# Layer norms of a gated cross-attention model: the power -1/2 of the variances in two operations a half, in place of one

## The chip, the cores and the metric

The kernel runs on one core of one Trainium2 chip. The time is that of a whole execution on the device, in microseconds (us); it is given as the median of several executions. The profiled execution has a span, from its first to its last instruction, and a time of its own, which is a little longer than the span.

The names of the engines: PE is the matrix engine (PEld its weight loads), DVE the vector engine, ACT the scalar engine, POOL the GpSimd engine, SP the engine that issues most transfers. Each works through its own instructions in order and waits on semaphores for the others.

## What is computed

Two blocks over 2 x 512 tokens of 128 numbers. Each adds a gated cross-attention and a gated feed-forward step to `x`, and each of the four steps reads a layer norm of `x`:

```python
def _layernorm(x, axis=-1, eps=1e-05):
    m = jnp.mean(x, axis=axis, keepdims=True)
    v = jnp.var(x, axis=axis, keepdims=True)
    return (x - m) / jnp.sqrt(v + eps)
...
x = x + jnp.tanh(g_xattn[0]) * _L0_xattn_ref(_layernorm(x, axis=-1), ctx_768, ...)
x = x + jnp.tanh(g_ffn[0]) * _L0_ffn_ref(_layernorm(x, axis=-1), ...)
x = x + jnp.tanh(g_xattn[1]) * _L1_xattn_ref(_layernorm(x, axis=-1), ctx_768, ...)
x = x + jnp.tanh(g_ffn[1]) * _L1_ffn_ref(_layernorm(x, axis=-1), ...)
```

The first attention has 16 heads and 32 keys, the first feed-forward step sends each token to one of 8 experts, the second attention works with ternary weights and codes of 8 bits, and the last step with blocks of 16 numbers in codes of 4 bits.

## The kernel before

The 1024 tokens stand as T = 8 tiles of 128 tokens, a token in each partition, in `xs`; tiles 0 to 3 are half 0 and tiles 4 to 7 half 1 (B = 2 halves of HT = 4 tiles). There is no scheduler: each engine has its list of instructions, written out by hand, with waits on counting semaphores between them.

A layer norm `l` (0 to 3) of a half goes like this. DVE takes the sums of each tile (line 1080, `st`), turns them into mean and variance (line 1085, `mv`) and adds the epsilon for the four tiles of the half in one operation (line 1087, `ve`, 128x4). POOL raises `ve` to the power -1/2 (line 301, the function `rstd`, `rs`, 128x4, one column for each tile). Then each tile is normalised: on DVE in one operation (line 1103, subtract and multiply), or on ACT in two, first the mean off (line 449 or 504), then the scale (line 453 or 509). Which engine takes which tile differs between the four layer norms:

- layer norm 0: DVE takes all eight tiles. PE transposes a half when its four tiles are there (line 631). Ahead of the transposes of half 0 PE has 22 matmuls on zeros (line 664).
- layer norm 1: DVE takes tiles 0 to 5, ACT tiles 6 and 7. PE transposes each half; between them stands one filler matmul (line 647).
- layer norm 2: ACT scales all eight. For half 1 two of the means are taken off by DVE. Beside that DVE takes the largest absolute value: of half 0 from the normalised tiles, of half 1 from the tiles without mean, times `rs` (line 1426, which needs the four columns). The result goes to PE (line 654, a transpose for the maximum over the partitions), ahead of the transposes of half 1.
- layer norm 3: DVE takes tiles 0, 1, 4, 5 and ACT 2, 3, 6, 7. DVE then takes the largest value of each block of the half (line 1131, `xam`), which needs all four tiles.

On POOL the order is: powers of layer norm 0, the eight subtractions of the first attention (line 312), powers of layer norm 1, the indirect transfers of the experts, two operations on the expert's results, powers of layer norm 2 and of half 0 of layer norm 3, one part of the scaling of half 0 (line 346), the power of half 1, and the rest of the last step (lines 351 to 377).

Of the kernel before, what the change touches and what calls it, by code (L numbers as in the profile page):

```python
# [16 lines left out]
ALU = mybir.AluOpType  # L17
# [4 lines left out]
B, N, D = 2, 512, 128  # L22
M, DC = 32, 96
T = B * N // P
HT = T // B
# [63 lines left out]
def build(nc, x, pk_a, pk_c, pk_h, pk_l, pk_f, moe_w1x, moe_w2, out):  # L89
# [7 lines left out]
    with ExitStack() as ctx:  # L97
        def sb(name, shape, dt=F32):
            return ctx.enter_context(nc.sbuf_tensor(name, shape, dt))

        def sem(name):
            return ctx.enter_context(nc.semaphore(name))
# [25 lines left out]
        ve, rs, mhalf = sb("ve", [P, T]), sb("rs", [P, T]), sb("mhalf", [P, HT])  # L128
# [108 lines left out]
        s = {n: sem(n) for n in names}  # L237
# [56 lines left out]
        def _(pool):  # L294
# [3 lines left out]

            def rstd(l, b):
                pool.wait_ge(s["var_ready"], B * l + b + 1)  # L300
                nc.gpsimd.tensor_tensor(rs[:, b * HT:(b + 1) * HT], ve[:, b * HT:(b + 1) * HT], mhalf[:],  # L301
                                        ALU.pow).then_inc(s["rstd_ready"], 1)

            for b in range(B):
                rstd(0, b)
# [74 lines left out]
        def _(act):  # L380
# [22 lines left out]
            for i in range(T + 2):  # L403
# [10 lines left out]
                if 1 <= i <= T:  # L414
                    t = i - 1
# [5 lines left out]
                if i >= 2:  # L421
                    t = i - 2
# [23 lines left out]
            def ln_rows(l, rows, s_rstd, done):  # L446
                dst = xn[:]
                for t in rows:
                    nc.scalar.activation(dst[:, t, :], xs[:, t, :], ACT.Identity, bias=negm[:, t:t + 1]).then_inc(s["xm_ready"], 1)  # L449
                act.wait_ge(s["rstd_ready"], s_rstd)  # L450
                for n, t in enumerate(rows):
                    act.wait_ge(s["xm_ready"], done + n + 1)
                    nc.scalar.activation(dst[:, t, :], dst[:, t, :], ACT.Copy, scale=rs[:, t:t + 1]).then_inc(s["xn1_ready"], 1)

# [42 lines left out]
            for b in range(B):  # L497
                act.wait_ge(s["negm_ready"], b + 2)
                if b == 0:
                    ln_rows(2, range(HT), s_rstd=2 * B + 1, done=len(LN1_ACT))  # L500
                    continue
                for t in range(HT, T):
                    if t not in LN2_DVE:
                        nc.scalar.activation(xc[:, t, :], xs[:, t, :], ACT.Identity, bias=negm[:, t:t + 1]).then_inc(s["xm_ready"], 1)
                act.wait_ge(s["rstd_ready"], 2 * B + 2)
                act.wait_ge(s["xn_ready"], T + len(LN1_DVE) + len(LN2_DVE))
                act.wait_ge(s["xm_ready"], len(LN1_ACT) + T - len(LN2_DVE))
                for t in range(HT, T):
                    nc.scalar.activation(xn[:, t, :], xc[:, t, :], ACT.Copy, scale=rs[:, t:t + 1]).then_inc(s["xn1_ready"], 1)

            act.wait_ge(s["text_inv"], 1)
# [83 lines left out]
            for i in range(T + 2):  # L595
# [16 lines left out]
                if i >= 2:  # L612
                    t = i - 2
# [445 lines left out]
        def _(dve):  # L1059
# [9 lines left out]
            def link(ins):  # L1069

                dve.wait_ge(s["dve_chain"], mark(ins))
# [26 lines left out]

            def ln_norm(l, b, rows=None):
                dst = xn[:]  # L1100
                dve.wait_ge(s["rstd_ready"], B * l + b + 1)
                for t in rows or range(b * HT, (b + 1) * HT):
                    v.tensor_scalar(dst[:, t, 0:D], xs[:, t, :], mv[:, t, 0:1], rs[:, t:t + 1], ALU.subtract,
                                    ALU.mult).then_inc(s["xn_ready"], 1)

# [37 lines left out]
            for i in range(T + 3):  # L1143
# [15 lines left out]
                if i >= 3:  # L1159
                    t = i - 3  # L1160
# [261 lines left out]
            dve.wait_ge(s["xn_ready"], T + len(LN1_DVE) + len(LN2_DVE))  # L1422
            dve.wait_ge(s["xm_ready"], len(LN1_ACT) + T - len(LN2_DVE))
            link(absmax(cmax[:], xc[:, tiles(1), :]))
            dve.wait_ge(s["rstd_ready"], 2 * B + 2)
            link(v.tensor_tensor(xmax[:, 1:1 + HT], cmax[:], rs[:, tiles(1)], ALU.mult))
            v.tensor_reduce(am[:, 3:4], xmax[:], AX, ALU.max).then_inc(s["gmax_in"], 1)
            site(3, P, 2).then_inc(s["text_inv"], 1)
# [313 lines left out]
```

## Time and profile before

| | before |
|---|---|
| median of three runs | 182.51 us (180.69 to 183.54) |
| the profiled execution | 182.94 us, span 181.1 us |
| PE busy | 158.5 us, 88% of the span |
| DVE busy | 132.0 us, 73% |
| ACT busy | 87.5 us, 48% |
| POOL busy | 67.5 us, 37% |
| chain that ended last: PE, DVE, ACT, DMA, POOL | 54%, 23%, 6%, 6%, 4% |
| line 301, all eight | 8.3 us, mean 1031 ns |
| TensorE's mean granted clock | 0.972 of 2.4 GHz |

Busy times are sums over the whole span; PE's hold many fillers that do no work of the model. What a change in one place is worth can only be read from the instructions around that place: who waits there, and for how long. The chain is followed back from the last instruction, at each step to what released it.

### The profile page before, as it was taken

What the parts mean: (1) busy time and instruction counts of PE and PEld (TensorE: products, weight loads), DVE (VectorE), ACT (ScalarE), POOL (GpSimd) and SP (SyncE); (2) the same over time, 40 slices, a digit from 0 to 9 for tenths busy, and PEclk for the clock granted to TensorE, in tenths of its full rate; (3) what the DMA queues carried; (4) which work ended last, traced back from release to release, by engine and by line L of the source; (5) the groups of instructions that cost most, each with busy time, mean ns of one, the idle gap of its engine ahead of it and who ended that gap; (6) DMA issues with size and microseconds to landing.
All of it is one profiled execution on the core that took longest, in us unless ns stands there. A gap on an engine that the chain in (4) does not pass through costs nothing.

```text
span 181.1 us, 3312 instructions
## 1 busy us (share of the span) xinstructions
PE 158.5 (88%) x1021; PEld 110.8 (61%) x1021; DVE 132.0 (73%) x455; ACT 87.5 (48%) x218; POOL 67.5 (37%) x75
## 2 busy tenths in 40 slices
PE   7999999999999899999999298898869758859784
PEld 5754777767748798999994145642225234336653
DVE  0684488989878488884829844547989787968982
ACT  3027876686735333334300813231896537456651
POOL 0224464002104777777704300000002453759670
PEclk9999999999999999999999858999999978999999
DMA  6999600000205877787140000000000000000112
GB/s 181 381 349 322 175 0 2 5 0 0 116 0 157 244 197 217 197 191 209 43 132 2 2 0 0 4 0 0 2 0 0 0 4 2 0 0 0 29 29 58
DMA packets 8656, 14.71 MB, mean 81 GB/s; under 512 B 944, under 2 KB 4144, under 8 KB 8512
## 3 DMA queue, kind: packets, MB, share of 16 engines
q1 hardware_dynamic: 7696, 12.44, 22.7%
q0 software_dynamic: 800, 1.64, 3.3%
q10 hardware_dynamic: 144, 0.43, 0.8%
q8 instruction: 8, 0.13, 0.3%
q14 instruction: 8, 0.07, 0.2%
HBM read 12.15 MB, written 2.36 MB: 80 GB/s over the span
## 4 chain that ended last, share of the span: by engine, by line
PE 54%; DVE 23%; ACT 6%; DMA 6%; issue 5%; POOL 4%; SPq 0%; DVEq 0%; ACTq 0%; POOLq 0%
PE bank L647 8%; PE bank L834 6%; PE bank L845 6%; PE bank L718 4%; PE bank L1022 3%; PE bank L694 3%; PE bank L1002 2%; DVE st L1080 2%; DMA xs<-in_x 2%; DVE hmax L1509 2%; DMA h1T<-y_tokens 2%; PE bank L745 2%; PE bank L736 2%; PE bank L708 2%; PE bank L818 2%
## 5 line engine op out<-in xcount | busy, mean ns | idle before, releaser
L647 PE MATMUL bank<-ph 128*128 128x512 f16 x139 | 37.0, 394 | 1.3 <-DVE xup L1139 0.9
L301 POOL TENSOR_TENSOR rs<-ve,mhalf 128x4 f32<-128x4 f32 x8 | 8.3, 1031 | 62.3 <-DVE ve L1087 62.2
L647 PEld LDWEIGHTS bank<-ph 128*128 128x128 f16 x139 | 13.5, 103 | 14.9 <-issue 2.8
L318 POOL DMA_INDIRECT xg<-x_tokens,idx x13 | 13.6, 1046 | 14.1 <-DVE idx L1283 10.4
L845 PE MATMUL bank<-w,hT 128*128 x120 | 16.2, 278 | 1.0 <-issue 1.0
L834 PE MATMUL bank<-xgT,w1t 128*128 128x128 f32 x120 | 16.2, 278 | 0.0
L845 PEld LDWEIGHTS bank<-w,hT 128*128 128x128 f32 x120 | 14.6, 191 | 1.5 <-issue 1.5
L834 PEld LDWEIGHTS bank<-xgT,w1t 128*128 128x128 f32 x120 | 14.6, 192 | 0.1
L331 POOL DMA_INDIRECT y_tokens<-xg,tok_of x12 | 12.6, 1049 | 3.7 <-issue 3.1
L1312 DVE TENSOR_SCALAR hT<-bank,w1t 128x128 f32<-128x128 f32 x30 | 9.1, 345 | 6.3 <-PE bank L834 6.3
L386 ACT ACTIVATE xgT<-bank 128x128 f32<-128x128 f32 x15 | 4.2, 277 | 19.4 <-PE bank L826 16.7
L312 POOL TENSOR_TENSOR sd<-h1T,mx 128x512 f32<-128x512 f32 x8 | 9.3, 1169 | 9.2 <-DVE mx L1149 9.2
L1080 DVE BATCH_NORM_STATS2 st<-xs 128x6 f32<-128x128 f32 x32 | 7.2, 281 | 5.2 <-DMA xs<-in_x 4.9
L386 ACT ACTIVATE h1T<-bank 128x512 f32<-128x512 f32 (+1 forms) x12 | 6.3, 525 | 9.3 <-PE bank L991 5.9
L1002 PE MATMUL bank<-wuT,h1T 128*128 128x352 f32 x16 | 7.3, 540 | 3.9 <-DVE sd L1660 3.9
L494 ACT ACTIVATE hT<-bank,w1t 128x128 f32<-128x128 f32 x30 | 9.3, 365 | 1.6 <-PE bank L834 1.6
L1149 DVE TENSOR_REDUCE mx<-h1T 128x16 f32<-128x512 f32 x8 | 5.5, 685 | 5.6 <-ACT h1T L386 5.6
L449 ACT ACTIVATE xn<-xs,negm 128x128 f32<-128x128 f32 x10 | 3.3, 390 | 12.3 <-DVE negm L1097 12.3
L664 PE MATMUL bank<-blank 128*128 128x256 f16 x56 | 8.2, 308 | 1.0 <-POOL blank L296 1.0
L694 PE MATMUL bank<-kbd,qT 128*128 128x512 f32 x16 | 8.2, 605 | 0.1
L718 PE MATMUL bank<-vx,exT 128*128 128x36 f32 x64 | 8.1, 273 | 0.0
L999 PE MATMUL bank<-wgT,h1T 128*128 128x352 f32 x16 | 7.1, 528 | 1.0 <-ACT h1T L386 1.0
(284 smaller groups left out, 372.6 us busy)
## 6 DMA issues: line engine op xcount, KB each, us to landing
w1t<-in_moe_w1x SPq DMA_DIRECT2D x15, 322.0 KB, 4.1
pl<-in_pk_l SPq DMA_DIRECT2D x1, 1284.5 KB, 8.8
pf<-in_pk_f SPq DMA_DIRECT2D x1, 560.0 KB, 9.6
xs<-in_x SPq DMA_DIRECT2D x2, 256.0 KB, 4.4
y_tokens<-blank SPq DMA_DIRECT2D x1, 512.0 KB, 10.7
x_tokens<-xn SPq DMA_DIRECT2D x2, 256.0 KB, 2.0
h1T<-y_tokens SPq DMA_DIRECT2D x2, 256.0 KB, 3.4
pa<-in_pk_a ACTq DMA_DIRECT2D x1, 420.0 KB, 3.5
```

What stands on the lines that cost most here:

```text
L312: nc.gpsimd.tensor_tensor(sd[:, k], scores[:, k], spread(mx[:, k, :], M), ALU.subtract).then_inc(s["s_shifted"], 1)
L318: nc.gpsimd.indirect_dma_start(out=xg[:, t, :], out_offset=None, in_=x_tokens, in_offset=bass.IndirectOffsetOnAxis(ap=idx[:, t:t + 1], axi ...
L331: nc.gpsimd.indirect_dma_start(out=y_tokens, out_offset=bass.IndirectOffsetOnAxis(ap=tok_of[:, t:t + 1], axis=0), in_=xg[:, t, :], in_offs ...
L386: return nc.scalar.activation(dst, src, ACT.Copy)
L494: nc.scalar.activation(hT[:, t % 2, c, :], bank[t % 2][:, c * P:(c + 1) * P], ACT.Relu, bias=w1t[:, t, HID + D + c:HID + D + c + 1]).then_ ...
L647: nc.tensor.matmul(bank[k][:].rearrange("p (a b) -> p a b", b=P), HF("ones"), HF("ones").unsqueeze(1).broadcast_to([P, 4, P]), start=True, ...
L694: nc.tensor.matmul(bank[i % 2][:], tok(qT, i), kbd[:, i // HT].rearrange("p h m -> p (h m)"), start=True, stop=True).then_inc(s["s_psum"], 1)
L718: mm = nc.tensor.matmul(bank[4 + t % 2][:, c * VW:(c + 1) * VW], tok(exT[:, t % 2], c), vx[:, t // HT, c, :], start=True, stop=True)
L834: mm = nc.tensor.matmul(out[:, c * P:(c + 1) * P], w1t[:, t, c * P:(c + 1) * P], xgT[:, t, :], start=True, stop=True)
L845: mm = nc.tensor.matmul(bank[2 + t % 2][:, 0:D], hT[:, t % 2, c, :], w2[:, bass.ds(e, 1), c, :].rearrange("p a d -> p (a d)"), start=(c == ...
L1002: nc.tensor.matmul(bank[2 * k + 1][:, 0:I4], tok(xqT, t), wuT[:], start=True, stop=True).then_inc(s["gu_psum"], 1)
L1080: v.bn_stats(st[:, t, :], xs[:, t, :]).then_inc(s["bn_done"], 1)
```

## The change

`rstd` issues two powers of two columns each, the first for tiles 0 and 1 of the half, the second for tiles 2 and 3, in place of one of four. Each counts the semaphore `rstd_ready` up by one, so this counts sixteen and not eight. Every reader of `rs` waits for the pair that its tile is in: `ln_norm` on DVE, `ln_rows` and the scales of layer norm 2 on ACT. Line 1426 waits for all of its half. Nothing else changes; the line of the power is now 302.

```diff
--- before.py
+++ after.py
@@ -298,8 +298,8 @@
 
             def rstd(l, b):
                 pool.wait_ge(s["var_ready"], B * l + b + 1)
-                nc.gpsimd.tensor_tensor(rs[:, b * HT:(b + 1) * HT], ve[:, b * HT:(b + 1) * HT], mhalf[:],
-                                        ALU.pow).then_inc(s["rstd_ready"], 1)
+                for t in range(b * HT, (b + 1) * HT, 2):
+                    nc.gpsimd.tensor_tensor(rs[:, t:t + 2], ve[:, t:t + 2], mhalf[:, 0:2], ALU.pow).then_inc(s["rstd_ready"], 1)
 
             for b in range(B):
                 rstd(0, b)
@@ -447,8 +447,8 @@
                 dst = xn[:]
                 for t in rows:
                     nc.scalar.activation(dst[:, t, :], xs[:, t, :], ACT.Identity, bias=negm[:, t:t + 1]).then_inc(s["xm_ready"], 1)
-                act.wait_ge(s["rstd_ready"], s_rstd)
                 for n, t in enumerate(rows):
+                    act.wait_ge(s["rstd_ready"], 2 * (s_rstd - 1) + t % HT // 2 + 1)
                     act.wait_ge(s["xm_ready"], done + n + 1)
                     nc.scalar.activation(dst[:, t, :], dst[:, t, :], ACT.Copy, scale=rs[:, t:t + 1]).then_inc(s["xn1_ready"], 1)
 
@@ -502,10 +502,10 @@
                 for t in range(HT, T):
                     if t not in LN2_DVE:
                         nc.scalar.activation(xc[:, t, :], xs[:, t, :], ACT.Identity, bias=negm[:, t:t + 1]).then_inc(s["xm_ready"], 1)
-                act.wait_ge(s["rstd_ready"], 2 * B + 2)
                 act.wait_ge(s["xn_ready"], T + len(LN1_DVE) + len(LN2_DVE))
                 act.wait_ge(s["xm_ready"], len(LN1_ACT) + T - len(LN2_DVE))
                 for t in range(HT, T):
+                    act.wait_ge(s["rstd_ready"], 4 * B + 2 + t % HT // 2 + 1)
                     nc.scalar.activation(xn[:, t, :], xc[:, t, :], ACT.Copy, scale=rs[:, t:t + 1]).then_inc(s["xn1_ready"], 1)
 
             act.wait_ge(s["text_inv"], 1)
@@ -1098,8 +1098,8 @@
 
             def ln_norm(l, b, rows=None):
                 dst = xn[:]
-                dve.wait_ge(s["rstd_ready"], B * l + b + 1)
                 for t in rows or range(b * HT, (b + 1) * HT):
+                    dve.wait_ge(s["rstd_ready"], 2 * (B * l + b) + t % HT // 2 + 1)
                     v.tensor_scalar(dst[:, t, 0:D], xs[:, t, :], mv[:, t, 0:1], rs[:, t:t + 1], ALU.subtract,
                                     ALU.mult).then_inc(s["xn_ready"], 1)
 
@@ -1422,7 +1422,7 @@
             dve.wait_ge(s["xn_ready"], T + len(LN1_DVE) + len(LN2_DVE))
             dve.wait_ge(s["xm_ready"], len(LN1_ACT) + T - len(LN2_DVE))
             link(absmax(cmax[:], xc[:, tiles(1), :]))
-            dve.wait_ge(s["rstd_ready"], 2 * B + 2)
+            dve.wait_ge(s["rstd_ready"], 4 * B + 4)
             link(v.tensor_tensor(xmax[:, 1:1 + HT], cmax[:], rs[:, tiles(1)], ALU.mult))
             v.tensor_reduce(am[:, 3:4], xmax[:], AX, ALU.max).then_inc(s["gmax_in"], 1)
             site(3, P, 2).then_inc(s["text_inv"], 1)
```

POOL, at the start of the program: the powers of layer norm 0 and the subtractions of the attention behind them (`mhalf` holds the exponent).

```order
-L301 ISA
-L301 TENSOR_TENSOR rs<-ve,mhalf 128x4 [waits var_ready,mhalf_set]
-L301 TENSOR_TENSOR rs<-ve,mhalf 128x4 [waits var_ready]
+L302 ISA
+L302 TENSOR_TENSOR rs<-ve,mhalf 128x2 [waits var_ready,mhalf_set]
+L302 TENSOR_TENSOR rs<-ve,mhalf 128x2
+L302 TENSOR_TENSOR rs<-ve,mhalf 128x2 [waits var_ready]
+L302 TENSOR_TENSOR rs<-ve,mhalf 128x2
 L312 TENSOR_TENSOR sd<-h1T,mx 128x512 [waits max_ready] x2
```

Two powers have become four; only the first of a half waits for DVE's `ve`.

ACT, in layer norm 2: the means off (lines 449 and 504; `oN` holds tiles without mean) and the scales (lines 453 and 509).

```order
 L449 ACTIVATE xn<-xs,negm 128x128 [waits negm_ready]
 L449 ACTIVATE xn<-xs,negm 128x128 x3
-L453 ACTIVATE xn<-xn,rs 128x128 [waits xm_ready,rstd_ready]
-L453 ACTIVATE xn<-xn,rs 128x128 [waits xm_ready] x3
+L453 ACTIVATE xn<-xn,rs 128x128 [waits xm_ready,rstd_ready] x4
 L504 ACTIVATE oN<-xs,negm 128x128 [waits negm_ready]
 L504 ACTIVATE oN<-xs,negm 128x128
-L509 ACTIVATE xn<-oN,rs 128x128 [waits xm_ready,xn_ready,rstd_ready]
-L509 ACTIVATE xn<-oN,rs 128x128 x3
+L509 ACTIVATE xn<-oN,rs 128x128 [waits rstd_ready,xm_ready,xn_ready]
+L509 ACTIVATE xn<-oN,rs 128x128 [waits rstd_ready] x3
```

The order is the same; each scale now has a wait for its pair of `rs`.

DVE, in layer norm 1: the last rows of the statistics and the six tiles that DVE normalises.

```order
 L1087 TENSOR_SCALAR ve<-mv 128x4 [waits aggr_done]
 L1097 TENSOR_SCALAR negm<-mv 128x4
-L1103 TENSOR_SCALAR xn<-xs,mv,rs 128x128 [waits rstd_ready]
-L1103 TENSOR_SCALAR xn<-xs,mv,rs 128x128 x3
-L1103 TENSOR_SCALAR xn<-xs,mv,rs 128x128 [waits rstd_ready]
-L1103 TENSOR_SCALAR xn<-xs,mv,rs 128x128
+L1103 TENSOR_SCALAR xn<-xs,mv,rs 128x128 [waits rstd_ready] x6
 L1220 TENSOR_TENSOR wtot<-bank,pc 128x7 [waits wtot_psum]
```

Here too the operations keep their places; tiles 1 to 3 and 5 have a wait of their own now.

## Rows read from the trace of the kernel before

**Rows 1.** The chain that ended last, in order of time: start, duration, what

```profile
6.45 1.03 POOL rs L301
```

**Rows 2.** All instructions of line 301 of the kernel before

```profile
L301 POOL TENSOR_TENSOR rs<-ve,mhalf x8: 1006/1018/1106, 6.5 to 143.4; 128x4 f32<-128x4 f32 x8
```

**Rows 3.** Timeline, layer norm 0: start, duration, engine, line, instruction, [idle before <-releaser]

```profile
5.86 2.57 PE L664 MATMUL bank<-blank 128*128 128x256 f16 x22
...
6.45 1.02 POOL L301 TENSOR_TENSOR rs<-ve,mhalf 128x4 f32<-128x4 f32 x1 [5.49 <-DVE ve L1087]
7.51 1.12 DVE L1103 TENSOR_SCALAR xn<-xs,mv,rs 128x128 f32<-128x128 f32 x4 [1.21 <-POOL rs L301]
...
8.69 0.66 PE L631 MATMUL bank<-pc,xn 128*128 128x128 f32 x4 [0.26 <-DVE xn L1103]
...
11.95 1.12 DVE L1103 TENSOR_SCALAR xn<-xs,mv,rs 128x128 f32<-128x128 f32 x4 [0.45 <-POOL rs L301]
...
14.56 0.69 DVE L1149 TENSOR_REDUCE mx<-h1T 128x16 f32<-128x512 f32 x1 [0.78 <-ACT h1T L386]
```

**Rows 4.** Timeline, layer norm 1

```profile
44.91 1.85 DVE L1103 TENSOR_SCALAR xn<-xs,mv,rs 128x128 f32<-128x128 f32 x6
...
46.16 0.69 ACT L453 ACTIVATE xn<-xn,rs 128x128 f32<-128x128 f32 x2 [0.42 <-POOL rs L301]
...
46.96 0.42 PEld L631 LDWEIGHTS bank<-pc,xn 128*128 128x128 f32 x4 [0.34 <-DVE xn L1103]
```

**Rows 5.** Timeline, layer norm 2

```profile
99.15 1.04 POOL L301 TENSOR_TENSOR rs<-ve,mhalf 128x4 f32<-128x4 f32 x1 [1.85 <-DVE ve L1087]
...
100.36 1.26 ACT L453 ACTIVATE xn<-xn,rs 128x128 f32<-128x128 f32 x4
...
101.64 1.05 POOL L301 TENSOR_TENSOR rs<-ve,mhalf 128x4 f32<-128x4 f32 x1 [1.44 <-DVE ve L1087]
101.66 0.69 ACT L504 ACTIVATE oN<-xs,negm 128x128 f32<-128x128 f32 x2
...
102.72 1.28 ACT L509 ACTIVATE xn<-oN,rs 128x128 f32<-128x128 f32 x4 [0.36 <-POOL rs L301]
103.36 0.17 DVE L1426 TENSOR_TENSOR xmax<-cmax,rs 128x4 f32<-128x4 f32 x1
...
103.77 0.18 PEld L654 LDWEIGHTS bank<-pc,am 128*128 128x128 f32 x1 [1.62 <-DVE am L1427]
...
104.05 0.71 PEld L631 LDWEIGHTS bank<-pc,xn 128*128 128x128 f32 x4
```

**Rows 6.** Timeline, layer norm 3

```profile
139.13 1.01 POOL L301 TENSOR_TENSOR rs<-ve,mhalf 128x4 f32<-128x4 f32 x1 [36.45 <-DVE ve L1087]
...
140.17 0.69 ACT L453 ACTIVATE xn<-xn,rs 128x128 f32<-128x128 f32 x2 [0.32 <-POOL rs L301]
...
140.97 0.69 DVE L1131 TENSOR_REDUCE xam<-xn 128x32 f32<-128x512 f32 x1
...
143.37 1.01 POOL L301 TENSOR_TENSOR rs<-ve,mhalf 128x4 f32<-128x4 f32 x1
...
144.59 0.72 POOL L351 TENSOR_TENSOR oT<-oN,qT 128x256 f32<-128x256 f32 x1 [0.21 <-ACT qT L558]
```

**Rows 7.** POOL's additions by line and shape: count, busy us, mean ns, idle

```profile
L375 POOL TENSOR_TENSOR w1t<-sd,w1t 128x352 f32<-128x352 f32 x6 | 5.6, 927 | 4.2 <-ACT w1t L558 4.2
...
L375 POOL TENSOR_TENSOR w1t<-sd,w1t 128x176 f32<-128x176 f32 x1 | 0.6, 552 | 0.0
```

**Rows 8.** Timeline, two operations of line 346 on POOL, the first alone, then both

```profile
148.68 0.62 POOL L346 TENSOR_TENSOR oN<-xn,xinv 128x256 f32<-128x256 f32 x1 [1.74 <-DVE xinv L1565]
...
148.68 1.20 POOL L346 TENSOR_TENSOR oN<-xn,xinv 128x256 f32<-128x256 f32 x2 [1.74 <-DVE xinv L1565]
```

**Rows 9.** Timeline of PE behind layer norm 2

```profile
104.95 3.62 PE L647 MATMUL bank<-ph 128*128 128x512 f16 x8
```

**Rows 10.** Stretch: us, each engine's busy (count), PE clock, DMA share, GB/s

```profile
103.80:106.00 2.20, 2.20 (x8) 1.45 (x9) 1.48 (x6) 0.97 (x2) 0.00 (x0) 0.50 0.02 4
```


## The prediction

> **What bounds the kernel now.** I read first the chain of waits that ended last, and looked for line 301 in it. The chain passes through the power operation once only, for half 0 of layer norm 0 [rows 1]; the seven others do not stand on it. Then I read line 301 alone: eight operations of 128x4, all between 1006 and 1106 ns, median 1018 [rows 2]. Last I read the timeline around each of the eight, to see who reads `rs`, whether that reader stood waiting, and what the next engine was waiting for. The reader is to see in [rows 3 to 6] that a result of `rs` which comes earlier is worth something only where the engine behind the reader is free earlier too, and that a result which comes later costs only what is more than the slack.
>
> **What the change adds and moves.** Each 128x4 power becomes two of 128x2, one behind the other on POOL. Call d the duration of the first and e the time by which the second ends later than the single operation ended. Tiles 0, 1 of a half are released 1.02 - d earlier, tiles 2, 3 are released e later. No DMA and no other instruction moves; the readers get one wait for each tile. Waits that are already met cost nothing here: on ACT the four operations of line 453, each with a wait, took 1.26 us and the four of line 509, of which only the first waits, 1.28 [rows 5].
>
> **The price of a 128x2 power.** The trace has none, so I bound it. From below: if all the time went by elements, d = 0.51 and e = 0. From above: if all of it were spent once for an instruction, d = 1.02 and e is nearly 1.0. The nearest rows on what POOL pays once are the additions of line 375: 927 ns for 352 elements a partition and 552 ns for half of them, so 2 x 552 - 927 = 177 ns do not depend on the size [rows 7]. An addition goes through four elements in (927 - 552) / 176 x 4 = 9 ns; the power needs 1018 - 177 = 841 ns more than the fixed part for its four columns, so nearly all of its time is the power's own arithmetic, and I take it to go by columns: d = 177 + 841 / 2 = 598 ns, or 0.60 us. For two independent operations in a row the trace has line 346: one took 0.62 us, the two 1.20 together [rows 8], an overlap of 0.04. So the pair takes 2 x 0.60 - 0.04 = 1.16 us and e = 1.16 - 1.02 = 0.14. That four columns are worked one after the other, and not side by side, is my choice; the first rival takes the other end.
>
> By the Trainium skill, page GPSIMD Engine Reference, section 2.1 (Instruction dispatch), the call of an instruction costs tens of cycles; at that page's 1.2 GHz, 50 cycles would be an estimated 0.04 us in place of my 0.177, e would be about 0, and the sum below would come to -0.31 in place of -0.17. No row here shows that dispatch by itself.
>
> **Place by place, with d = 0.60 and e = 0.14.**
>
> Layer 0, half 0 [rows 3]. DVE waits for `rs` until 7.51, 0.04 us after POOL's end. With the change tile 0 starts at 6.45 + 0.60 + 0.04 = 7.09. The four operations step by (1.12 - 0.34) / 3 = 0.26 us (the last one takes 0.34), so tile 2 could start at 7.61; its scale is there at 6.45 + 1.16 + 0.04 = 7.65. DVE ends at 7.65 + 0.26 + 0.34 = 8.25, not at 8.63: 0.38 earlier. But PE cannot use all of it: its 22 matmuls on `blank` stand ahead of the transposes and end at 5.86 + 2.57 = 8.43, and its idle time before the transposes is 0.26 us. Gain 0.26; behind it the queries, the scores and the loop over the tiles follow from PE's order and move along.
>
> Layer 0, half 1: DVE waits 0.45 us for it, but the scores of tiles 0 to 3 need only half 0, and DVE's next critical step waits 0.78 us for ACT after the work on this half (the wait of line 1149) [rows 3]. Nothing, either way, as long as the pair ends less than 0.78 us later.
>
> Layer 1, half 0: DVE turns to it at 44.91 without a wait, as its own queue lets it. Nothing. Layer 1, half 1 [rows 4]: ACT scales tiles 6 and 7, both in the second pair, so they come 0.14 later than 46.16, and end at 46.99 in place of 46.85. PE loads for these transposes at 46.96, behind a filler matmul; ACT's end plus 0.04 is 46.89, so 0.07 us is slack. Loss 0.07. DVE's tiles 4 and 5 come from the first pair and no longer wait, which PE can't use, since it waits for tiles 6 and 7.
>
> Layer 2, half 0 [rows 5]: ACT is still subtracting means when `rs` ends at 100.19; it reads tile 2 at about 100.36 + 0.58 = 100.94, far behind 100.37. Nothing. Layer 2, half 1: ACT waits 0.36 us before line 509. With the change the scale is there at 101.64 + 0.60 + 0.04 = 102.28; ACT's own line 504 ends at 102.35, so it starts at about 102.38, not 102.72, and ends at 103.66. The transposes cannot use 0.34 of that: PE has to load for the reduction of line 654 at 103.77 first, which comes from DVE and doesn't move. They load at 104.05; the least step to them is the 0.18 us that a load takes there, so at most 0.10 is to be had. I take half, gain 0.05. DVE's line 1426 needs all four columns at 103.36; they are there at 102.84.
>
> Layer 3, half 0 [rows 6]: DVE takes tiles 0 and 1, and starts them when its own queue lets it. ACT takes tiles 2 and 3 from the second pair: it waits until 140.17 now, 140.31 then, and ends at 141.00 in place of 140.86. DVE's maximum of line 1131 starts at 140.97 and needs both; 140.86 + 0.04 leaves a slack of 0.07. Loss 0.07. Layer 3, half 1: the pair ends at 144.53; POOL's next operation waits for ACT until 144.59. Nothing.
>
> **The sum**: -0.26 + 0.07 - 0.05 + 0.07 = -0.17 us. Against the profiled execution (182.94 us, span 181.1) that gives 182.77. That execution is 0.43 us above the median of the three timed runs, 182.51, so for a median I forecast 182.51 - 0.17 = 182.3 us. The three runs lie between 180.69 and 183.54, so a gain of this size drowns in them; about 2% (3.65 us) is what a measurement of this kernel tells from no change.
>
> **The rivals.**
>
> *Slower: the power costs the same for two columns as for four.* Then d = 1.02, and with the overlap e = 0.98. Layer 0, half 0: tile 2 starts at 7.51 + 0.98 = 8.49 in place of 8.03, cost 0.46. Layer 1, half 1: 0.98 - 0.07 = 0.91. Layer 2, half 0: ACT meets tile 2 some 0.27 later and ends at 101.89, when DVE turns to it anyway, nothing. Layer 2, half 1: line 1426 waits until 101.64 + 2.02 + 0.04 = 103.70, cost 0.34, and ACT's tiles 2 and 3 come 0.40 later; 0.37 between them. Layer 3, half 0: 0.98 - 0.07 = 0.91; half 1 delays POOL's rounding by 0.8, in front of a later wait of POOL's own that is longer (1.74 us) [rows 8]. Together 2.65 us: 185.6 against the profiled time, 185.2 against the median. For it: all eight take the same time and none has another size, so nothing in the trace excludes it. Against it: 0.84 us would have to be spent on starting a routine, nearly five times what an addition spends. It decides from the point where the two losses of e - 0.07 eat the gains of 0.31, at e = 0.225, so a pair of more than 1.24 us. By the Trainium skill, GPSIMD Engine Reference, section 7 (Performance pitfalls for Q7 kernels), a dependent chain of fp32 operations pays 4 cycles a link, and an unroll into four or more independent accumulators hides it: a routine that works four columns side by side would lose just that with two, and this rival is what comes of it; one that works them in turn would lose nothing.
>
> *Half and half*: 0.51 us once and 0.13 for a column, d = 0.77, e = 0.47. Then -0.05, +0.40, -0.05 and +0.40 at the four places: +0.70, so 183.2 against the median.
>
> *The clock.* PE's granted clock is 0.50 from 103.8 on [rows 10], that is 1.2 GHz, and PE then goes through eight fillers in 3.62 us [rows 9] before the first matmul of the text projection. If an earlier start there gave it 2.4 GHz sooner, up to half of that, 1.8 us, would fall away: 180.7. Against it: PE's wait before 103.77 comes from DVE's chain, which the change does not shorten.
>
> **How the numbers follow.** Columns in turn 0.57; half and half 0.20; all paid once 0.18; the clock 0.05. The predicted time is that of the first, 182.3 us. Its own range is given by the scatter of a median of such runs, about 181.2 to 183.4. The middle case reaches from 183.2 to some 184.4, and I put the upper end there; left out are the larger part of the rival with 0.18 and the clock. Faster by over 2% would need 3.65 us, which no case gives: 0.02 for scatter. Slower by over 2% would need the slow rival (2.65 us) and a microsecond of scatter: 0.05. Within 2%: 0.93.
>
> **What would show it.** Right: line 302 shows sixteen operations of about 0.6 us; DVE's first normalisation starts near 7.1 and PE's idle time before its first transposes is gone; ACT's scales in layers 1 and 3 start 0.1 to 0.2 us later against their `ve` than before. Wrong: operations of about 1 us, with DVE waiting a second time between tiles 1 and 2, and ACT's waits in layers 1 and 3 grown by nearly a microsecond; or a stage far from any layer norm that has changed its length.

## The result and the profile after

The changed kernel is slower: 183.17 us median of 20 runs (181.40 to 184.22) against 182.09 for the kernel before in 20 runs (180.46 to 183.54), ratio 1.0057 with a 95% interval of [1.0029, 1.0085], or +1.04 us [+0.53, +1.55]. Run once more beside the experiments it gave 1.0084 [1.0043, 1.0124]. The forecast was 182.3 us and a gain of 0.17. Ratios and intervals leave out the runs that lie over 1.5% above the fastest of their kernel.

The profiled execution of the changed kernel has a span of 180.1 us, a microsecond *less* than that of before (181.1). That comes from the matrix engine's clock in one stretch and not from the change: from 148 to 152 us the granted clock was 0.65 in the execution before and 1.00 in the one after. Two later profiles of kernels with splits have it low there too (0.69 in e_l1, 0.57 in e_l13). First before, then after (stretch, then busy time and count for PE, PEld, DVE, ACT, POOL, then the clock, DMA share and GB/s):

```profile
148.00:152.00 4.00, 4.00 (x11) 2.43 (x10) 2.14 (x8) 1.75 (x5) 1.20 (x2) 0.65 0.01 4
```

```profile
148.00:152.00 4.00, 3.42 (x12) 1.99 (x12) 3.45 (x11) 2.62 (x7) 1.56 (x3) 1.00 0.02 4
```

From PE's first gate matmul to its first down matmul (L999 to L1022) this makes 15.5 us before and 14.0 after. So two profiled executions can't be compared by their spans; what the change did is read from places, against the instruction that begins each.

Line 302 of the changed kernel, all sixteen, against [rows 2], and who waited for it:

```profile
L302 POOL TENSOR_TENSOR rs<-ve,mhalf x16: 684/699/805, 6.5 to 144.5; 128x2 f32<-128x2 f32 x16
...
  ACT xn L453: 1.6, 2
  DVE xn L1103: 0.9, 1
```

A power of two columns takes 0.70 us, not 0.60, and ACT's waits for `rs` in line 453 have become 1.6 us in two places (0.42 and 0.32 before, [rows 4, 6]). The timeline of the changed kernel around the places where `rs` is waited for, to be read against [rows 3 to 6]:

```profile
6.46 1.38 POOL L302 TENSOR_TENSOR rs<-ve,mhalf 128x2 f32<-128x2 f32 x2 [5.49 <-DVE ve L1087]
7.20 1.28 DVE L1103 TENSOR_SCALAR xn<-xs,mv,rs 128x128 f32<-128x128 f32 x4 [0.89 <-POOL rs L302]
...
8.53 0.66 PE L631 MATMUL bank<-pc,xn 128*128 128x128 f32 x4
...
44.87 1.56 POOL L302 TENSOR_TENSOR rs<-ve,mhalf 128x2 f32<-128x2 f32 x2 [0.69 <-DVE ve L1087]
...
46.02 0.63 PE L631 MATMUL bank<-pc,xn 128*128 128x128 f32 x4
...
46.46 0.69 ACT L453 ACTIVATE xn<-xn,rs 128x128 f32<-128x128 f32 x2 [0.87 <-POOL rs L302]
...
47.26 0.43 PEld L631 LDWEIGHTS bank<-pc,xn 128*128 128x128 f32 x4 [0.79 <-issue]
47.30 0.63 PE L631 MATMUL bank<-pc,xn 128*128 128x128 f32 x4 [0.43 <-ACT xn L453]
...
101.80 1.38 POOL L302 TENSOR_TENSOR rs<-ve,mhalf 128x2 f32<-128x2 f32 x2 [1.10 <-DVE ve L1087]
...
102.64 1.28 ACT L509 ACTIVATE xn<-oN,rs 128x128 f32<-128x128 f32 x4
...
103.52 0.17 DVE L1426 TENSOR_TENSOR xmax<-cmax,rs 128x4 f32<-128x4 f32 x1
...
103.93 0.18 PEld L654 LDWEIGHTS bank<-pc,am 128*128 128x128 f32 x1 [1.61 <-DVE am L1427]
...
103.99 0.87 PEld L631 LDWEIGHTS bank<-pc,xn 128*128 128x128 f32 x4
...
139.22 1.45 POOL L302 TENSOR_TENSOR rs<-ve,mhalf 128x2 f32<-128x2 f32 x2 [36.05 <-DVE ve L1087]
...
140.70 0.69 ACT L453 ACTIVATE xn<-xn,rs 128x128 f32<-128x128 f32 x2 [0.76 <-POOL rs L302]
...
141.50 0.69 DVE L1131 TENSOR_REDUCE xam<-xn 128x32 f32<-128x512 f32 x1 [0.41 <-ACT xn L453]
...
143.90 1.34 POOL L302 TENSOR_TENSOR rs<-ve,mhalf 128x2 f32<-128x2 f32 x2
...
145.20 0.72 POOL L351 TENSOR_TENSOR oT<-oN,qT 128x256 f32<-128x256 f32 x1
145.20 1.01 DVE L1582 TENSOR_TENSOR oT<-oT,qT 128x256 f32<-128x256 f32 x1
```

- Layer norm 0: DVE starts 0.31 us earlier (7.20 for 7.51) and PE 0.16 earlier (8.53 for 8.69). The pair takes 1.38 us, so the second pair of tiles waits again: the four operations of line 1103 take 1.28 us in place of 1.12.
- Layer norm 1, half 1: the pair takes 1.56 us where one operation took 1.11. ACT's two tiles are in the second pair; it waits 0.87 us and PE's second transposes start 1.28 us behind the first (46.02, 47.30). Before it was 0.82, as the first two rows below from the kernel before show. Loss 0.46.
- Layer norm 2, half 1: line 1426 stands 1.72 us behind the power's start, as before. The loads of the transposes come 0.06 us behind that of line 654 in place of 0.28, but the fillers behind them start only 0.05 us nearer.
- Layer norm 3, half 0: from the power to DVE's block maximum it is 2.28 us (139.22, 141.50) in place of 1.84 [rows 6]. Loss 0.44; the maximum now waits 0.41 us for ACT.
- Layer norm 3, half 1: the pair ends so late that POOL's line 351 no longer waits for ACT; it starts 3.70 us behind the block maximum (145.20) in place of 3.62 (144.59) [rows 6]. DVE's line 1582 beside it takes 1.01 us in place of 0.92, the last row below, and PE's first gate matmul (L999) stands 6.63 us behind the block maximum in place of 6.55. Loss 0.08.

```profile
46.17 0.63 PE L631 MATMUL bank<-pc,xn 128*128 128x128 f32 x4
...
46.99 0.63 PE L631 MATMUL bank<-pc,xn 128*128 128x128 f32 x4
...
144.68 0.92 DVE L1582 TENSOR_TENSOR oT<-oT,qT 128x256 f32<-128x256 f32 x1
```

Together -0.16 + 0.46 - 0.05 + 0.44 + 0.08 = +0.77 us on the chain. The interval of the measured loss, 0.53 to 1.55, holds that.

The chain that ended last, which passed through one power before [rows 1], now passes through three, that of layer norm 0 and those of the two places where ACT's tiles are late:

```profile
6.46 1.39 POOL rs L302 x2
...
44.87 1.57 POOL rs L302 x2
...
139.22 1.46 POOL rs L302 x2
```

### The profile page after: what moved, and what is told of

The parts are those of the page before. It is cut to its first block, busy times and chain, and to the rows that moved or that the text cites. A ratio compares the mean times of both kernels' runs of the same rounds, so it can differ in the third digit from the quotient of the medians.

```text
span 180.1 us, 3326 instructions
## 1 busy us (share of the span) xinstructions
PE 156.7 (87%) x1021; PEld 109.9 (61%) x1021; DVE 132.0 (73%) x455; ACT 87.4 (48%) x218; POOL 70.6 (39%) x83
## 4 chain that ended last, share of the span: by engine, by line
PE 45%; DVE 27%; issue 8%; POOL 7%; ACT 6%; DMA 5%; DVEq 0%; ACTq 0%; POOLq 0%
PE bank L647 6%; PE bank L834 5%; PE bank L718 4%; PE bank L845 4%; DVE st L1080 3%; PE bank L1022 3%; POOL y_tokens L331 3%; PE bank L694 3%; POOL rs L302 2%; DMA xs<-in_x 2%; DVE hmax L1509 2%; PE bank L736 2%; PE bank L708 2%; PE bank L1002 2%; DMA h1T<-y_tokens 2%
## 5 line engine op out<-in xcount | busy, mean ns | idle before, releaser
L302 POOL TENSOR_TENSOR rs<-ve,mhalf 128x2 f32<-128x2 f32 x16 | 11.2, 717 | 60.7 <-DVE ve L1087 60.6
L318 POOL DMA_INDIRECT xg<-x_tokens,idx x13 | 13.6, 1045 | 14.1 <-DVE idx L1283 10.4
L1002 PE MATMUL bank<-wuT,h1T 128*128 128x352 f32 x16 | 6.7, 498 | 4.0 <-DVE sd L1660 4.0
L718 PEld LDWEIGHTS bank<-vx,exT 128*128 128x128 f32 x64 | 7.8, 192 | 0.2
```

What stands on the lines that cost most here:

```text
L302: nc.gpsimd.tensor_tensor(rs[:, t:t + 2], ve[:, t:t + 2], mhalf[:, 0:2], ALU.pow).then_inc(s["rstd_ready"], 1)
L318: nc.gpsimd.indirect_dma_start(out=xg[:, t, :], out_offset=None, in_=x_tokens, in_offset=bass.IndirectOffsetOnAxis(ap=idx[:, t:t + 1], axi ...
L718: mm = nc.tensor.matmul(bank[4 + t % 2][:, c * VW:(c + 1) * VW], tok(exT[:, t % 2], c), vx[:, t // HT, c, :], start=True, stop=True)
L1002: nc.tensor.matmul(bank[2 * k + 1][:, 0:I4], tok(xqT, t), wuT[:], start=True, stop=True).then_inc(s["gu_psum"], 1)
```

## The experiments

Each was measured against the kernel before on the same chip, in 6 to 12 runs; the chips differ from one group of experiments to the next. "Clock" in the table is the mean granted clock over the compared runs, of the kernel and of the kernel before beside it; "chain" is what the profile of that kernel shows at the places above, in us: PE's first to second transposes in layer norm 1 less 0.82, the power to the block maximum in layer norm 3 less 1.84, and what belongs to layer 0, layer 2 and half 1 of layer 3.

| kernel | chain | ratio [95%] | in us | clock, before |
|---|---|---|---|---|
| changed, again (e_again) | +0.81 | 1.0084 [1.0043, 1.0124] | +1.5 | 0.980, 0.988 |
| e_waits | 0 | 1.0017 [0.9979, 1.0055] | +0.3 | 0.986, 0.985 |
| e_l0 | 0 | 0.9990 [0.9957, 1.0024] | -0.2 | 0.987, 0.985 |
| e_rest | -0.2 | 1.0000 [0.9960, 1.0040] | 0.0 | 0.984, 0.987 |
| e_l1 | +0.46 | 1.0102 [1.0052, 1.0153] | +1.9 | 0.974, 0.985 |
| e_l3 | +0.44 | 1.0072 [1.0036, 1.0108] | +1.3 | 0.981, 0.985 |
| e_l13 | +0.90 | 1.0084 [1.0053, 1.0116] | +1.5 | 0.980, 0.985 |
| e_l13_fill | +0.90 | 1.0086 [1.0057, 1.0115] | +1.6 | 0.982, 0.985 |
| e_l1_fill | +0.45 | 1.0037 [0.9998, 1.0075] | +0.7 | 0.984, 0.987 |
| e_swap | +0.38 | 1.0051 [1.0024, 1.0079] | +0.9 | 0.983, 0.985 |
| e_shift1 | +0.29 | 1.0039 [1.0011, 1.0068] | +0.7 | 0.985, 0.988 |
| e_idle1 | +0.31 | 1.0033 [0.9998, 1.0068] | +0.6 | 0.984, 0.987 |
| e_shift3 | +0.32 | 1.0036 [1.0007, 1.0064] | +0.7 | 0.985, 0.988 |
| e_four | +2.1 | 1.0175 [1.0131, 1.0219] | +3.2 | 0.975, 0.988 |

**The price of a power (e_price).** The kernel before, with unused operations on POOL in its idle time, each but the last waiting for the one ahead of it (`pb` holds 2.0, `pe_` the exponent). It ran once, for these prices alone.

```diff
+ for n in (1, 2, 3, 4, 5, 8, 16, 32):
+     nc.gpsimd.tensor_tensor(po[:, 0, 0:n], pb[:, 0:n], pe_[:, 0:n], ALU.pow).then_inc(s["mhalf_set"], 1)
+     n_price += 1
+     pool.wait_ge(s["mhalf_set"], n_price)
+ for op in (ALU.add, ALU.mult):
+     for n in (2, 4, 8, 32):
+         nc.gpsimd.tensor_tensor(po[:, 1, 0:n], pb[:, 0:n], pe_[:, 0:n], op).then_inc(s["mhalf_set"], 1)
...
+ for n in range(2):
+     nc.gpsimd.tensor_tensor(po[:, 2 + n, 0:2], pb[:, 0:2], pe_[:, 0:2], ALU.pow).then_inc(s["mhalf_set"], 1)
```

> The kernel before, with powers of 1, 2, 3, 4, 5, 8, 16 and 32 columns, additions and products of 2, 4, 8 and 32, and two independent powers of 2, on POOL while it has nothing to do between layer norms 2 and 3; their results are used nowhere. If a power is a fixed part and a part for each column, through 699 ns for two and 1018 for four: 0.38 + 0.16 n us, so 0.54, 0.70, 0.86, 1.02, 1.18, 1.66, 2.94 and 5.5. If columns are worked in groups of four side by side: the same time for 1 to 4 but for what is fetched, and a step from 4 to 5. If the fixed part belongs to every operation on POOL and not to the power, an addition of two columns costs 0.3 us or more; if it is the power's own, under 0.2.

POOL's groups by shape in this kernel (line, operation, count, busy us, mean ns, idle):

```profile
L350 POOL TENSOR_TENSOR po<-pb,pe_ 128x32 f32<-128x32 f32 x1 | 5.4, 5429 | 0.1
L350 POOL TENSOR_TENSOR po<-pb,pe_ 128x16 f32<-128x16 f32 x1 | 2.9, 2902 | 0.1
...
L350 POOL TENSOR_TENSOR po<-pb,pe_ 128x8 f32<-128x8 f32 x1 | 1.6, 1637 | 0.1
L359 POOL TENSOR_TENSOR po<-pb,pe_ 128x2 f32<-128x2 f32 x2 | 1.4, 697 | 0.1
L350 POOL TENSOR_TENSOR po<-pb,pe_ 128x5 f32<-128x5 f32 x1 | 1.2, 1168 | 0.1
L350 POOL TENSOR_TENSOR po<-pb,pe_ 128x4 f32<-128x4 f32 x1 | 1.1, 1057 | 0.1
L350 POOL TENSOR_TENSOR po<-pb,pe_ 128x3 f32<-128x3 f32 x1 | 0.9, 851 | 0.1
...
L350 POOL TENSOR_TENSOR po<-pb,pe_ 128x2 f32<-128x2 f32 x1 | 0.7, 704 | 0.1
L355 POOL TENSOR_TENSOR po<-pb,pe_ 128x2 f32<-128x2 f32 x2 | 0.6, 322 | 0.2
...
L350 POOL TENSOR_TENSOR po<-pb,pe_ 128x1 f32<-128x1 f32 x1 | 0.5, 547 | 0.0
L355 POOL TENSOR_TENSOR po<-pb,pe_ 128x32 f32<-128x32 f32 x2 | 0.5, 253 | 0.2
L355 POOL TENSOR_TENSOR po<-pb,pe_ 128x8 f32<-128x8 f32 x2 | 0.4, 207 | 0.2
L355 POOL TENSOR_TENSOR po<-pb,pe_ 128x4 f32<-128x4 f32 x2 | 0.4, 203 | 0.2
```

The power is a straight line, (5429 - 547) / 31 = 157 ns a column and 547 - 157 = 390 ns once, and there is no step between four and five. Additions and products of 4, 8 and 32 columns take 203, 207 and 253 ns in all. Those of 2 columns take 322, above the 0.3 us named ahead as the sign that every operation pays the fixed part; each was the first of its kind in the queue, and why it is dearer than one of four columns is not shown. So 200 to 320 of the 390 ns are what other operations pay too, and the rest is the power's own. The two independent powers of two columns (line 359) take 1.37 us together, an overlap of 0.02 to 0.03 us where the forecast had 0.04.

**The waits alone (e_waits).** One operation of four columns, but all readers wait tile by tile.

A table gives the pieces of columns of each half, here one piece everywhere, and `rs_count` the count at which a tile's piece is there.

```diff
- nc.gpsimd.tensor_tensor(rs[:, b * HT:(b + 1) * HT], ve[:, b * HT:(b + 1) * HT], mhalf[:], ALU.pow).then_inc(s["rstd_ready"], 1)
+ for lo, hi in RS_PIECES[l, b]:
+     cols = slice(b * HT + lo, b * HT + hi)
+     nc.gpsimd.tensor_tensor(rs[:, cols], ve[:, cols], mhalf[:, lo:hi], ALU.pow).then_inc(s["rstd_ready"], 1)
...
- act.wait_ge(s["rstd_ready"], s_rstd)
  for n, t in enumerate(rows):
+     act.wait_ge(s["rstd_ready"], rs_count(l, t))
```

> The power stays one operation of four columns; only the readers wait for each tile by itself, as in the changed kernel, so the edit has its waits and not its split. If the lost time comes from the second pair ending later, this runs like the kernel before: ratio 1.000, at most 0.3 us either way. If it comes from the waits that the readers got, it shows the whole loss: ratio 1.0057, +1.0 us.

Ratio 1.0017, an interval that holds both 1.000 and half the loss; the mean clock is that of before, and its profile shows PE's second transposes of layer norm 1 0.83 us behind the first. The waits don't show on the chain.

**Where the splits cost (e_l0, e_l13, e_l1, e_l3, e_rest).** These are e_waits with other entries in that table, keyed by layer norm and half. For e_l13:

```diff
- (1, 1): ((0, 4),)
- (3, 0): ((0, 4),)
+ (1, 1): ((0, 2), (2, 4))
+ (3, 0): ((0, 2), (2, 4))
```

e_l1 has the first of them alone, e_l3 the second alone, e_l0 the two of layer norm 0, and e_rest all but these two.

> Split only in layer norm 0 (both halves), one operation of four columns in layer norms 1 to 3. If the loss sits where ACT's tiles are in the second pair (layers 1 and 3), only the gain of layer 0 is left: PE's first transposes at 8.5 in place of 8.7 and the rest shifted by it, -0.15 us, ratio 0.999. If a split costs wherever it stands (POOL's queue, the waits), about a quarter of the loss: +0.25 us, ratio 1.0014.

> Split only in layer norm 1 half 1 and layer norm 3 half 0, the two places where ACT's two tiles are both in the second pair. If the later second pair is the cause: ACT's scales end some 0.35 us later in both places, PE's second transposes of layer 1 +0.3 to 0.4 us, DVE's block maximum of layer 3 +0.4 us, together +0.8 us, ratio 1.0045. If the loss is spread over all eight splits: a quarter of it, +0.25 us, ratio 1.0014.

> Split only in layer norm 1 half 1. If the later second pair is the whole cause: ACT's scales of tiles 6 and 7 end about 0.4 us later, PE's second transposes with them, +0.4 us, ratio 1.002. If a changed stretch of idle time on PE also lowers its clock behind it, more runs stand at a lower mean clock than before and the loss is larger than the shift that the trace shows at 48 us.

> Split only in layer norm 3 half 0. If the later second pair is the whole cause: DVE's block maximum starts 0.44 us later and the rest with it, ratio 1.0025. If PE's longer idle time there (1.35 us in place of 0.91) lowers its clock in the last step more often, the loss is 0.8 us or more, ratio 1.0045 and up, and more runs show a mean clock of 0.98 and less.

> All splits but those of layer norm 1 half 1 and layer norm 3 half 0. If these two carry the whole loss, time on the chain and clock alike, what is left is the gain of layer norm 0: -0.15 us, ratio 0.999, and mean clocks as before. If the other six also cost something: ratio 1.002 or more.

The two places whose ACT tiles are both in the second pair carry the loss: with both split it is +1.5 us, with all the others split it is 0.0 [-0.7, +0.7]. The gain of layer norm 0 can't be told from nothing. One reason shows in the profiles of e_l0 and e_rest: there PE's 22 matmuls on zeros began at 6.76 and 6.54 us, not at 5.86 [rows 3], because the matmuls on zeros ahead of them took longer, and PE, not DVE, set when the transposes began. Thirteen of those ahead, before and then in e_l0:

```profile
3.77 1.71 PE L664 MATMUL bank<-blank 128*128 128x256 f16 x13
```

```profile
3.77 2.98 PE L677 MATMUL bank<-blank 128*128 128x256 f16 x13
```

This belongs to the execution and not to the split: the 22 begin at 6.28 us in e_waits, which has no split, and at 6.62 in e_again, the second profile of the changed kernel. e_l1 and e_l3 lost more than the 0.46 and 0.44 us that their chains show, and e_l13 a little more than the 0.90. e_l1, with six runs, lost more than e_l13, which holds its split and another, so some of this is scatter. The next runs went after the rest.

**Is it the clock behind PE's idle time? (e_l13_fill, e_l1_fill, e_idle1, e_shift1).** The profile of e_l1 has a low clock behind layer norm 1, where the kernel before has 1.00 (two stretches of e_l1):

```profile
48.00:52.00 4.00, 4.00 (x26) 2.76 (x25) 2.75 (x13) 2.00 (x7) 0.00 (x0) 0.82 0.17 66
52.00:56.00 4.00, 3.89 (x33) 1.58 (x31) 2.06 (x15) 1.28 (x4) 0.00 (x0) 0.75 0.00 0
```

PE's idle time ahead of the second transposes is longer there. e_l13_fill and e_l1_fill put two fillers in it (the first also at layer norm 3), e_shift1 puts the fillers there without a split, and e_idle1 makes PE wait without a split, by one more copy on ACT.

```diff
  transpose_half(1, 6, 0)
- keep_clock(1, 1)
+ keep_clock(3, 1)        # e_l13_fill, e_l1_fill, e_shift1
...
- keep_clock(5, 7)
+ keep_clock(7 if ready == "xup_ready" else 5, 7)        # e_l13_fill
...
+ if l == 1:        # e_idle1, on ACT behind its wait for rs
+     nc.scalar.activation(late[:], pl[:, 0:256], ACT.Copy)
```

> As e_l13 (split in layer norm 1 half 1 and layer norm 3 half 0), with two more filler matmuls on PE at both places, so that PE's idle time there is what it was before. If the part of that loss beyond the 0.85 us seen in the chain came from the clock, it goes: ratio 1.0047, mean clocks as before. If the clock has nothing to do with it, the ratio stays at 1.008.

> As e_l1 (split in layer norm 1 half 1 alone), with two more filler matmuls on PE in the stretch in which it would be idle. If PE's idle time costs the clock: the ratio falls from 1.010 to 1.002 to 1.004, and mean clocks rise to those of before. If it doesn't: 1.007 to 1.010 again.

> The kernel before without any split; in layer norm 1 half 1 ACT does one more copy of 256 columns (used nowhere) after it has `rs` and ahead of its two scales, so that PE stands idle about 0.4 us longer before its second transposes, as with a split there. If longer idle time on PE in that place costs clock behind it, as the profile of e_l1 suggests: some runs with a low clock near 50 us, ratio 1.005 to 1.010. If only the shift counts: 1.002 to 1.004, as with e_shift1, which shifts by as much but keeps PE busy.

> The kernel before without any split, with two more filler matmuls on PE between its two groups of transposes in layer norm 1: PE is never idle longer, but everything behind is about 0.4 us later, as with a split there. If the loss of a split in that place is the shift alone: ratio 1.002 and mean clocks as before (0.985). If a shift of the later stages by itself costs them clock: fewer runs at 0.99, ratio 1.004 to 1.005. If what lost clock was PE's idle time and not the shift, this kernel is the cheaper one: 1.002, where e_l1 has 1.010.

The two stretches of e_l1_fill, and the second one of the changed kernel run again:

```profile
48.00:52.00 4.00, 4.00 (x35) 2.81 (x32) 2.60 (x12) 1.99 (x6) 0.00 (x0) 1.00 0.17 66
52.00:56.00 4.00, 3.80 (x41) 2.01 (x38) 3.13 (x21) 2.58 (x8) 0.00 (x0) 1.00 0.01 4
```

```profile
52.00:56.00 4.00, 3.88 (x33) 1.58 (x31) 2.05 (x15) 1.28 (x4) 0.00 (x0) 0.74 0.00 0
```

With the fillers the stretch stands at 1.00 and the loss of e_l1 falls from 1.9 to 0.7 us, but the intervals overlap and the two ran on different chips. The changed kernel has the low stretch in one of its two profiles (0.74 above, none in the first). Against it: e_l13 has the same idle time there and no low stretch in its profile, e_l13_fill lost as much as e_l13, and e_idle1, which waits but by 0.31 us and not 0.46, shows no low stretch and loses no more than e_shift1, which keeps PE busy. Where the low stretch does stand, it costs 1.2 us: from the start of the last matmul of the logits to the start of ACT's first `slots` operation (L774 to L474) it is 4.7 us in the profiles of e_l1 and of the changed kernel run again, 3.5 in all others. What brings it is not settled.

How much of the losses goes with the clock can be estimated from the runs. Over all compared runs, each kernel on each chip taken by itself, a run whose mean clock is 0.010 lower took 0.7 us longer on average. Compared at an equal mean clock by that rate, the losses are 1.0 us (e_l1), 0.8 (e_l3), 1.2 (e_l13), 1.3 (e_l13_fill), 1.2 (e_again), 0.9 (e_swap) and 2.2 (e_four), each give or take 0.4 to 0.6. All but e_swap's then agree with the chain within that margin. Why these kernels got a lower clock more often stays open.

A second thing moves between executions: the stretch in which the experts' results go out to memory and come back, from POOL's last write of them (line 331) to the `ve` of layer norm 2. It is 9.81 us before (89.09 to 98.90), 11.73 in e_swap (89.77 to 101.50), 10.95 in e_four, and 9.6 to 10.4 in the other profiles, with splits and without. Whether a delay in layer norm 1 lengthens it was not tested.

**Time on the chain without POOL (e_shift3).** One more unused operation on DVE ahead of layer norm 3's block maximum:

```diff
+ link(v.tensor_scalar(late[:], xn_rows[:, 0:256], 1.0, None, ALU.mult))
  fp4_x_scales(0)
```

> The kernel before without any split, with one more operation on DVE (a copy of 256 columns, used nowhere) ahead of the block maximum of layer norm 3, about 0.4 us on the chain, in the place of the 0.44 us that a split costs there. If that loss is time on the chain at this place, whatever makes it: the same as e_l3, ratio 1.0025 by the chain and up to the 1.007 that e_l3 shows. If it needs POOL's second operation: 1.0025 at most and mean clocks as before.

It put 0.32 us on the chain, less than meant, and lost 0.7 [0.1, 1.2]. So a delay costs time there without POOL's second operation too. Whether it costs as much as e_l3's, 1.3 us for 0.44 on the chain, the two intervals don't tell.

**The order of the pair (e_swap).** All eight split, with the second pair of the half first in the two places.

```diff
- (1, 1): ((0, 2), (2, 4))
- (3, 0): ((0, 2), (2, 4))
+ (1, 1): ((2, 4), (0, 2))
+ (3, 0): ((2, 4), (0, 2))
```

> All eight splits as in the changed kernel, but in layer norm 1 half 1 and layer norm 3 half 0 the pair of ACT's tiles (2, 3 of the half) is done first. If the order of the pair decides: in layer 1 ACT is early, DVE's tiles 4 and 5 come 0.14 later, and PE's transposes start as before, so the 0.45 us of that place is gone. In layer 3 DVE's tiles 0 and 1 now wait 0.4 us in ACT's place, so that loss stays. Together +0.3 us, ratio 1.002 to 1.003 in place of 1.0057. If it is the number of operations on POOL and not who reads which pair, the ratio stays near 1.0057.

The chain moved as the order says: ACT no longer waits, DVE does, by 0.58 us in layer norm 1 and 0.21 in layer norm 3; PE's second transposes stand 1.09 us behind the first (+0.27), the block maximum 2.09 behind the power (+0.25). The forecast for this run had the 0.45 us of layer norm 1 gone; 0.27 of it are back, because DVE's tiles 4 and 5 now wait. The ratio is 1.0051, and its interval holds the forecast of 1.003 and the 1.0057 of the change, so the time does not decide.

**Four operations in place of two (e_four).** Every entry of the table:

```diff
- ((0, 2), (2, 4))
+ ((0, 1), (1, 2), (2, 3), (3, 4))
```

> Every power in four operations of one column. By the price measured (0.39 + 0.158 n us; 0.55 for one column), the fourth ends about 1.05 us later than the single operation did. If the chain through ACT's tiles carries the loss: +0.3 us in layer norm 0, +1.0 in layer norm 1 half 1, +0.4 in layer norm 2 (line 1426 and ACT's last tiles then wait), +1.0 in layer norm 3, together 2.7 us, ratio 1.015. If the loss of the changed kernel came from the clock alone and not from the late pair: near 1.006, as with two.

Its first half (the four powers, DVE's first and last normalisation, PE's transposes):

```profile
6.50 2.10 POOL L315 TENSOR_TENSOR rs<-ve,mhalf 128x1 f32<-128x1 f32 x4 [5.54 <-DVE ve L1100]
7.09 0.35 DVE L1116 TENSOR_SCALAR xn<-xs,mv,rs 128x128 f32<-128x128 f32 x1 [0.74 <-POOL rs L315]
...
8.64 0.35 DVE L1116 TENSOR_SCALAR xn<-xs,mv,rs 128x128 f32<-128x128 f32 x1 [0.17 <-POOL rs L315]
...
9.04 0.66 PE L644 MATMUL bank<-pc,xn 128*128 128x128 f32 x4 [0.57 <-DVE xn L1116]
```

Now DVE waits for each tile. PE begins 2.54 us behind the power's start in place of 2.24; the other places show +0.80 (layer 1), +0.52 (line 1426) and +0.80 (layer 3 half 0), together +2.4 us. In layer 3 half 1 some 0.3 us come back: POOL is so late there that DVE's line 1582 runs without it, in 0.43 us and not 0.92, and from the block maximum to the first down matmul (L1022) it is 20.2 us in place of 20.5. That leaves +2.1 on the chain; +3.2 [2.4, 4.0] were measured against a forecast of 2.7. The loss grows with how late the last piece is.

**The changed kernel again (e_again).** No edit.

> The changed kernel once more beside these, for the mean clock of its runs and of the runs of before on one chip. By the chain +0.75 us (1.004). If part of its loss is clock, its runs stand lower in mean clock than those of before, and the ratio is above 1.004; if not, the mean clocks agree and the ratio is 1.004.

Its runs stood at 0.980 of the clock, those of before at 0.988, and the ratio is 1.0084, above the 1.004 named ahead. Its profile has no gain in layer norm 0, and in layer norm 3 half 0 the pair took 1.34 us, not 1.45.

## Why the prediction was wrong

The step that failed is the price of a 128x2 power, "d = 177 + 841 / 2 = 598 ns" and from it "e = 0.14". Measured are d = 0.70 and e = 0.33 to 0.45. The 177 ns, what additions pay once, fit additions (203 ns for a whole one of four columns) and not the power, which pays 390: a row of another operation gave the fixed part, and it was used as if the operation had no start of its own. That the rest goes by columns was right (157 ns each, up to 32).

What hung on it:

- Layer norm 0, gain forecast 0.26, in the profile 0.16: with a pair of 1.38 us the second pair of tiles waits again. In other executions PE's matmuls on zeros begin later and take the rest of it, a limit that the forecast named but took at one profile's value.
- Layer norm 1 half 1 and layer norm 3 half 0, loss forecast e - 0.07 each. With e = 0.45 and 0.44 it gives 0.38 and 0.37; measured were 0.46 and 0.44, so there was no slack. The forecast reckoned 0.04 us behind ACT's end, a step that it had read from POOL to DVE. PE's load and DVE's block maximum stand 0.11 us behind ACT's end in both kernels (before 46.85 to 46.96 and 140.86 to 140.97, after 47.15 to 47.26 and 141.39 to 141.50).
- Layer norm 2 half 1, forecast -0.05, came as forecast between these two profiles, but it can't be told from scatter: from the power to the first matmul of the text projection (line 922) it is 6.73 and 6.67 us here, and 5.95 to 6.82 in the kernels without a split there. Layer norm 2 half 0 stayed without effect.
- Layer norm 3 half 1, forecast nothing, lost 0.08: with e = 0.33 POOL comes too late for line 351, where the forecast's 0.14 left it waiting for ACT. In e_rest the same split came out the other way. DVE's line 1582 began 0.02 us ahead of POOL and took 0.42 us, and the first down matmul came 0.14 earlier.
- The point from which it decides, a pair of 1.24 us, was passed: 1.34 to 1.56. With the measured price its own rule says slower.
- The middle rival (0.51 us once, 0.13 a column, +0.70 us) was nearer to the measured price (d = 0.77, measured 0.70, chosen 0.60), and its sum is near the measured chain, +0.77. In part that is luck: it has 0.05 for the gain of layer norm 0, where 0.16 were measured, and nothing for layer norm 3 half 1. It had a chance of 0.20, since the choice was made by the row of the addition.
- Two slips in the rivals' sums change nothing: with the overlap of 0.04 the pair of the slow rival takes 2.00 us, not the 2.02 used for line 1426 (cost 0.32, not 0.34), and the middle rival's e is 0.48, not 0.47.
- That no case reaches 2% held: +1.04 is 0.6%, and the time lay within the stated range; that range was as wide as the scatter and the middle rival, so it says nothing for the price.
- Not forecast: every kernel with a delay at one of the two places lost more than its chain shows, by 0.2 to 1.4 us, and six of them (e_l1, e_l3, e_l13, e_l13_fill, e_swap, e_four) by more than their intervals allow; the three without a delay (e_waits, e_l0, e_rest) lost nothing beyond theirs. The kernels that lost ran at a mean clock that was lower by 0.002 to 0.013, and at 0.7 us for 0.010 this accounts for the excess within its margin in all but e_swap. But e_rest ran 0.003 lower and lost nothing, and filling PE's idle time helped in e_l1_fill and not in e_l13_fill. What lowers the clock stays open.

The Trainium skill, page GPSIMD Engine Reference, section 7 (Performance pitfalls for Q7 kernels), sets a dependent chain against one that is unrolled over independent elements. The straight line from 1 to 32 columns agrees with columns worked in turn: two columns lost nothing of an overlap, and what made the pair dear is the fixed part. Section 2.1 (Instruction dispatch) of that page has tens of cycles for the call; a whole addition of four columns took 203 ns here, an estimated 240 cycles at the page's 1.2 GHz. The forecast that e would be near 0 if the call were all that is paid once is far from the measured 0.33 to 0.45.

## What to carry to other kernels

Before an operation is cut in two, measure that operation at two sizes: the part that is paid once is not the same for every operation of an engine, and here it was 390 ns where a whole addition of four columns took 203. Then ask for each reader which piece it is in. A cut helps a reader of the first piece only where the engine behind it is free earlier, and it delays a reader of the last piece by about the whole fixed part (0.33 to 0.45 us here for 0.39); a cut by tiles should follow which engine reads which tile, place by place.

No version beat the kernel before: e_rest and e_l0, which keep only harmless splits, stand at 1.000 and 0.999 with intervals of 0.3 to 0.4%.

## What was not expected of the hardware

Low stretches of the matrix engine's clock move between executions of one program and hide changes of this size. Each cost 1.2 to 1.6 us where real work stood in it (L774 to L474: 4.7 us for 3.5; L999 to L1022: 15.3 to 15.5 for 14.0). The same power also differs from place to place: four columns took 1.11 us beside DVE's normalisation in layer norm 1 half 1 and 1.01 to 1.05 in the other places, and the pair 1.56 there and 1.34 to 1.45 in the others. DVE's line 1582 took 0.92 us where POOL's line 351 had begun ahead of it, and 0.42 in e_rest, where DVE began 0.02 us ahead; POOL's took 0.98 there and 0.72 in the kernels before and after.
